# Reordering the first attention of a two-layer gated cross-attention kernel: who copies which half of the queries, and when TensorE does the weighted values

## The chip, the cores and the metric

The kernel runs on one NeuronCore of a Trainium2 chip. The metric is the device time of one execution in microseconds (us). The engines are TensorE (PE in the profile, its weight loads PEld), VectorE (DVE), ScalarE (ACT), GpSimd (POOL) and SyncE (SP, which issues the DMAs). They run on their own and meet through semaphores.

## The reference, cut to what matters

The reference is two layers of cross-attention and expert feed-forward. The change touches the first cross-attention alone: 2 batches of 512 tokens, 16 heads of 64 values, 154 keys.

```python
q = layernorm(hidden_states @ Wq, by head); k = layernorm(encoder @ Wk, by head); v = encoder @ Wv
scores = jnp.einsum('bhnd,bhmd->bhnm', q, k) * scale
attn = jax.nn.softmax(scores, axis=-1)
out = jnp.einsum('bhnm,bhmd->bhnd', attn, v)
x = x + tanh(g) * (out.reshape(B, N, INNER) @ Wo + bo)
```

## The kernel before, in words

**Groups and halves.** The 16 heads of a batch are taken four at a time: a group is four heads of one batch with all its 512 tokens, so there are eight groups, 0 to 7. Queries are kept as a high and a low float16 part, 128 values per token and head, and must be turned round: `queries_in(g, half)` (its matmuls at L413) turns two heads of group g, eight 128x128 transposes into one PSUM bank; `queries_out(eng, g, half)` copies that bank into the tile `qT`. Half 0 is heads 0 and 1, half 1 is heads 2 and 3. Both halves go through bank 5 (group 0's half 1 alone has bank 4), so that half 1 may be turned only when half 0 is copied, and half 0 of the next group only when half 1 is copied. ScalarE copies half 0 (L501) and VectorE half 1 (L503).

**The steps of a group.** `scores_for_max(g, j)` (L377) multiplies head j's queries by the 154 keys, in two pieces of two token tiles each, into banks 0 and 1. VectorE takes the maxima out of each piece (L546), and a bank may be written again when its maxima are out. After the fourth head VectorE turns the maxima (L554) and SyncE puts them into a spare row of `qT` with four DMAs (L508). `scores(g, n)` (L391; the tail of 26 keys of all four heads, the fourth in order, at L396) then forms the scores with the maximum taken off, in five slots, into banks 2 and 3 in turn: slot n waits until slot n-2 has been read. ScalarE reads each slot twice with an exponential (L521 to float32, L524 to float16), GpSimd subtracts the two (L534) for the low part. `summed(g)` (L423, L426) adds up the exponentials and `times_values(g, half)` (L436, L439) multiplies them by the values, two halves. VectorE's `weighted(g)` turns the sums, takes reciprocals, turns them back (L560 to L563) and multiplies each half (L566). `projected` (L446) multiplies by Wo.

**The order.** Each engine runs one list in program order. The loop in `attention_pe` runs iteration `it` from -2 to 8 and interleaves three groups: scores of group `it`, the maxima of group `it`+1, the sums and weighted values of group `it`-1, and the queries and first head of group `it`+2. TensorE's order in an iteration before the change is: scores 0, maxima 1, scores 1, maxima 2, scores 2, maxima 3, sums, scores 3 (the tail), values half 0, scores 4, queries half 0, values half 1, queries half 1, maxima of head 0. VectorE's: maxima 1 to 3, the turn of the maxima, `weighted`, the query copy, maxima of head 0. ScalarE's: the five pairs of exponentials, the query copy.

**The entry.** Before the loop the projections run in jobs; VectorE normalises each query tile in two halves (L1020, semaphore `s_qn`), ScalarE takes high parts (L1343, L1350, L1356), GpSimd low parts (L1206, L1215, the latter ending in `s_kl`). At L1492 TensorE waits until all eight query tiles are normalised, since the last tile's projection lies in banks 2 and 3, which the scores will use. At L512 ScalarE waits for all of `s_kl` before anything of the attention, because its exponentials go over the memory from which GpSimd takes the keys' low parts.

Of the kernel before, what the change touches and what calls it, by code (L numbers as in the profile page):

```python
# [31 lines left out]
T = B * TB  # L32
# [23 lines left out]
def build(nc, x_d, out_d, rows_d, ident_d, tri_d, ctx_d, wq_d, wk_d, wv_d, wo_d, cols_d, fmq_d,  # L56
          wgate_d, wdown_d, wrouter_d, fcw_d, wr_d, w1_d, b1_d, w2_d, b2_d):
    with ExitStack() as ctx:
# [289 lines left out]
        def groups():  # L348


            return range(-2, GT + 1)
# [13 lines left out]
        def attention_pe(pe):  # L365
            def scores_for_max(g, j):
                i, b, h = where(g, j)
                if j == 0:
                    pe.wait_ge(s_qea, g + 1)
                if j == 2:  # L370
                    pe.wait_ge(s_qed, g + 1)
                for half in range(2):
                    if i:
                        pe.wait_ge(s_mx, 2 * (i - 1) + half + 1)
                    for u in range(2):
                        t = 2 * half + u
                        last = pe.matmul(ps[:, half, u * M:u * M + M], qT[:, g % 3, j, t * P:t * P + P],  # L377
                                         kT[:, 0, b, h, 0:M], start=True, stop=True)
                    last.then_inc(s_s1, 1)
# [21 lines left out]
            def queries_in(g, half):  # L401
                if g % NG == 0 and half == 0:
                    pe.wait_ge(s_ql, TB * (g // NG + 1))
                    pe.wait_ge(s_kl, NG * (g // NG + 1))
                if g and half:
                    pe.wait_ge(s_qea, g + 1)
                elif g:
                    pe.wait_ge(s_qed, g)
                o = ps[:, q_bank(g, half), :].bitcast(F16)
                for u in range(2):  # L410
                    h = G * (g % NG) + 2 * half + u
                    for t in range(TB):
                        last = pe.transpose(o[:, u * N + t * P:u * N + t * P + P],  # L413
                                            q_stack[:, TB * (g // NG) + t, h, :], ident16[:])
                last.then_inc(s_qt, 1)
# [35 lines left out]
            for it in groups():  # L451
                ahead, now, behind = 0 <= it + 1 < GT, 0 <= it < GT, 0 <= it - 1 < GT
                if now:
                    scores(it, 0)
# [10 lines left out]
                if behind:  # L465
                    summed(it - 1)
                if now:
                    scores(it, 3)
                if behind:
                    times_values(it - 1, 0)  # L470
                if now:
                    scores(it, 4)
                if it + 2 < GT:
                    queries_in(it + 2, 0)
                if behind:
                    times_values(it - 1, 1)
                if it + 2 < GT:
                    queries_in(it + 2, 1)
                    scores_for_max(it + 2, 0)
                if it in (GT - 2, GT - 1):  # L480
# [15 lines left out]
        def queries_out(eng, g, half):  # L496
            o = ps[:, q_bank(g, half), :].bitcast(F16).rearrange("p (u n) -> p u n", u=2)
            dst = qT[:, g % 3, 2 * half:2 * half + 2, :]
            eng.wait_ge(s_qt, 2 * g + half + 1)
            if half == 0:  # L500
                eng.activation(dst, o, ACT.Copy).then_inc(s_qea, 1)  # L501
# [9 lines left out]
        def attention_act(act):  # L511
            act.wait_ge(s_kl, GT)  # L512
            for it in groups():
                for n in range(SL):
                    if not 0 <= it < GT:
# [9 lines left out]
                if it + 2 < GT:  # L525
                    queries_out(act, it + 2, 0)

# [10 lines left out]
        def attention_dve(dve, link, midway):  # L538
# [30 lines left out]
            for it in groups():  # L569
# [5 lines left out]
                if it + 2 < GT:  # L575
                    queries_out(dve, it + 2, 1)
                    maxima(it + 2, (0,))
# [852 lines left out]
        def _(pe):  # L1430
# [60 lines left out]
            keys_transposed(GT - 1)  # L1491
            pe.wait_ge(s_qn, 2 * T)  # L1492
            pe.wait_ge(s_kf, GT)
# [184 lines left out]
```

## Time and profile before

| what | value |
|---|---|
| median of three runs | 407.11 us (404.04 to 408.2) |
| the profiled execution's own time | 408.36 us |
| its span in the profile | 406.5 us, 5775 instructions |
| busy: PE, DVE, ACT, POOL | 317.6, 245.0, 174.8, 172.9 us |

The profiled execution is one of those at the upper end; its span is what the trace covers, 1.9 us less than its own time. A timeline row gives the start from the beginning of the span, the time from the first start to the last end of the instructions merged into it, and in brackets how long the engine had stood idle before it and who released it. Matmuls overlap each other, so the time that a step takes of TensorE is read from its start to the start of the next step, and not from its duration. The first attention runs from about 77 to 185 us.

### The profile page before, as it was taken

The numbers are of one execution on the slowest core, as the hardware profiler recorded it, in microseconds if no ns is written. First come the engines' busy times: TensorE is split into PE (matmuls) and PEld (weight loads), VectorE is DVE, ScalarE is ACT, GpSimd is POOL, SyncE is SP. The second block draws the span as 40 slices with busy tenths as digits, with TensorE's granted clock in tenths as the row PEclk, the third lists the DMA queues.
The fourth block names the chain that finished last, engine by engine and source line by source line (L and its number), as shares of the span: only waits on it lengthen the run. The fifth ranks groups of instructions, "written<-read, shape, count | busy, mean of one in ns | idle before, by whom it ended". The sixth has DMA issues, their size and how long they took to land.

```text
span 406.5 us, 5775 instructions
## 1 busy us (share of the span) xinstructions
PE 317.6 (78%) x1960; PEld 165.1 (41%) x1960; DVE 245.0 (60%) x619; ACT 174.8 (43%) x343; POOL 172.9 (43%) x197
## 2 busy tenths in 40 slices
PE   1979979557989999994899469999999853079940
PEld 0334434334433345473464234333335442068730
DVE  5895885653777775346368945457666657136631
ACT  2355955726666664503629030245553311056600
POOL 6613853925557655794024420022321402513343
PEclk9996996756999999997689976699999965569965
DMA  8500000400000000002000000011122000131022
GB/s 251 183 1 0 2 0 1 168 0 2 1 2 2 3 0 2 2 28 78 0 2 0 0 0 3 1 52 54 55 70 88 1 0 8 51 93 27 27 65 84
DMA packets 14443, 14.30 MB, mean 35 GB/s; under 512 B 2760, under 2 KB 10960, under 8 KB 14288
## 3 DMA queue, kind: packets, MB, share of 16 engines
q1 hardware_dynamic: 13904, 12.90, 10.0%
q0 software_dynamic: 512, 1.05, 0.9%
q8 instruction: 16, 0.26, 0.3%
q14 instruction: 11, 0.09, 0.1%
HBM read 10.83 MB, written 3.01 MB: 34 GB/s over the span
## 4 chain that ended last, share of the span: by engine, by line
PE 54%; POOL 14%; DVE 13%; issue 8%; ACT 5%; DMA 4%; SPq 1%; POOLq 0%; ACTq 0%; DVEq 0%
PE ps L606 8%; PE ps L1544 6%; POOL el L534 6%; PE ps L1438 4%; PE ps L446 4%; PE ps L1587 3%; PE ps L1452 3%; PE ps L1599 2%; PE ps L615 2%; PE ps L624 2%; PE ps L594 2%; PE ps L640 2%; PE ps L635 2%; PE ps L645 2%; POOL sorted_tokens L1278 2%
## 5 line engine op out<-in xcount | busy, mean ns | idle before, releaser
L534 POOL TENSOR_TENSOR el<-e,eh 128x512 f16<-128x512 f32 x40 | 45.9, 1158 | 38.0 <-ACT eh L524 37.7
L720 DVE TENSOR_REDUCE qT<-ps 128x2 f32<-128x308 f32 x64 | 28.0, 472 | 30.8 <-PE ps L606 30.8
L1270 POOL TENSOR_TENSOR big<-stage,big 128x512 f16<-128x512 f32 x16 | 18.5, 1179 | 62.0 <-ACT big L1404 62.0
L521 ACT ACTIVATE e<-ps 128x512 f32<-128x512 f32 x40 | 24.0, 599 | 33.0 <-PE ps L391 26.4
L606 PE MATMUL ps<-kT,big 64*128 64x308 f32 x128 | 34.2, 527 | 1.8 <-DVE qT L720 1.8
L546 DVE TENSOR_REDUCE mx<-ps 128x2 f16<-128x308 f32 x64 | 27.8, 479 | 5.7 <-PE ps L377 4.7
L606 PEld LDWEIGHTS ps<-kT,big 64*128 64x128 f32 x128 | 15.4, 205 | 27.6 <-DVE qT L720 20.2
L1438 PE MATMUL ps<-stage,ctxT 128*128 128x512 f32 x48 | 24.7, 664 | 0.1
L377 PE MATMUL ps<-kT,qT 128*128 128x154 f16 x128 | 19.8, 263 | 5.9 <-DVE mx L546 3.3
L1544 PE MATMUL ps<-big,work 128*128 128x512 f16 x96 | 22.9, 400 | 1.7 <-DVE work L1051 1.7
L524 ACT ACTIVATE eh<-ps 128x512 f16<-128x512 f32 x40 | 23.9, 597 | 0.0
L1206 POOL TENSOR_TENSOR big<-work,big 128x252 f16<-128x252 f32 x32 | 20.2, 666 | 7.3 <-ACT big L1343 7.2
L1260 POOL TENSOR_TENSOR work<-work 128x512 f32<-128x512 f32 (+2 forms) x12 | 9.8, 819 | 31.3 <-DVE work L1070 30.7
L391 PE MATMUL ps<-qT,kT 128*128 128x512 f16 x64 | 21.0, 416 | 2.0 <-DMA qT<-mx0T 1.3
L1452 PE MATMUL ps<-ident,work 128*128 128x128 f32 x64 | 16.5, 318 | 6.1 <-POOL work L1170 5.0
L754 PE MATMUL ps<-ident,e 128*128 128x128 f32 x32 | 8.8, 428 | 15.6 <-DVE e L928 15.6
L1424 ACT ACTIVATE stage<-ps,b1s 128x128 f32<-128x128 f32 x60 | 17.2, 371 | 8.3 <-PE ps L1587 8.2
L1438 PE MATMUL ps<-stage,el 128*128 128x512 f32 x32 | 19.4, 736 | 0.5 <-ACT el L762 0.3
L1170 POOL TENSOR_SCALAR kT<-stage 128x512 f16<-128x512 f32 x15 | 9.3, 618 | 24.5 <-ACT stage L1424 24.5
L566 DVE TENSOR_TENSOR work<-ps,big 128x512 f32<-128x512 f32 x16 | 11.0, 691 | 12.4 <-PE ps L439 12.4
L1301 ACT ACTIVATE lnv<-lnv 128x8 f32<-128x8 f32 x4 | 0.8, 208 | 40.4 <-DVE lnv L924 40.4
L1317 ACT ACTIVATE work<-ps 128x512 f32<-128x512 f32 x24 | 13.6, 592 | 10.6 <-PE ps L1438 10.6
(249 smaller groups left out, 707.6 us busy)
## 6 DMA issues: line engine op xcount, KB each, us to landing
stage<-w_in SPq DMA_DIRECT2D x16, 256.0 KB, 2.9
stage<-wdown_in SPq DMA_DIRECT2D x1, 1024.0 KB, 4.8
sorted_tokens<-kT SPq DMA_DIRECT2D x1, 960.0 KB, 7.8
work<-sorted_tokens SPq DMA_DIRECT2D x3, 256.0 KB, 3.3
sorted_outputs<-work SPq DMA_DIRECT2D x3, 256.0 KB, 2.3
stage<-wk_in SPq DMA_DIRECT2D x1, 512.0 KB, 3.5
x<-x_in SPq DMA_DIRECT2D x1, 512.0 KB, 7.2
stage<-wv_in SPq DMA_DIRECT2D x1, 512.0 KB, 8.0
```

The costliest lines, as they stand in the source:

```text
L377: last = pe.matmul(ps[:, half, u * M:u * M + M], qT[:, g % 3, j, t * P:t * P + P], kT[:, 0, b, h, 0:M], start=True, stop=True)
L391: last = pe.matmul(ps[:, s_bank(n), :], kT[:, w, b, h, 0:KA], qT[:, g % 3, slot, :], start=(w == 0), stop=(w == 1))
L521: act.activation(e32[:, slot, :], ps[:, s_bank(i), :], ACT.Exp).then_inc(s_e, 1)
L524: act.activation(eh[:, it % 2, slot, :], ps[:, s_bank(i), :], ACT.Exp).then_inc(s_eh, 1)
L534: pool.tensor_tensor(el[:, g % 2, slot, :], e32[:, slot, :], eh[:, g % 2, slot, :], ALU.subtract).then_inc(s_el, 1)
L546: dve.tensor_reduce(mx0[:, g % 2, 2 * half:2 * half + 2, j], ps[:, half, 0:2 * M].rearrange("p (u m) -> p u m", u=2), AX.X, ALU.max).then_ ...
L606: pe.matmul(ps[:, 6 + u, 0:2 * M], qT1[lo:hi, g, t * P:t * P + P], kb[lo:hi, g, 2 * u:2 * u + 2, 0:M], start=True, stop=True, tile_positio ...
L720: dve.tensor_reduce(mx1[:, g % 2, t, 2 * u:2 * u + 2], ps[:, 6 + u, 0:2 * M].rearrange("p (j m) -> p j m", j=2), AX.X, ALU.max, negate=Tru ...
L1206: last = pool.tensor_tensor(qs[:, t, h:h + G, 1, 0:HD - 1], qn[:, t % 2, h:h + G, 0:HD - 1], qs[:, t, h:h + G, 0, 0:HD - 1], ALU.subtract)
L1438: pe.matmul(pair(n)[:, half, :], x, w[:, half * 512:half * 512 + 512], start=True, stop=True)\
L1452: last = pe.transpose(ps[:, 6 + j // 2, o:o + w], km[0:w, c, h0 + j].rearrange("p a d -> p (a d)"), ident[0:w, 0:w])
L1544: last = pe.matmul(ps[:, 2 * (t % 2) + u, :], hh0[:, c, a, t * P:(t + 1) * P], wds[:, w, c, u * 512:u * 512 + 512], start=(n == 0), stop=( ...
```

## The change

The wait of L512 moves into iteration 0, ahead of the first exponential, and the wait of L1492 is lowered by one query tile and made whole in iteration 0, ahead of the first scores. VectorE now copies half 0 and ScalarE half 1, with the waits exchanged to match. In TensorE's order the first half of the weighted values goes ahead of scores 3 and the second half behind it; the queries' half 0 goes ahead of scores 4, and the maxima of head 0 go ahead of the queries' half 1. The new order is: scores 0, maxima 1, scores 1, maxima 2, scores 2, maxima 3, sums, values half 0, scores 3, values half 1, queries half 0, scores 4, maxima of head 0, queries half 1. No instruction is added or left out.

```diff
--- before.py
+++ after.py
@@ -366,9 +366,9 @@
             def scores_for_max(g, j):
                 i, b, h = where(g, j)
                 if j == 0:
+                    pe.wait_ge(s_qed, g + 1)
+                if j == 2:
                     pe.wait_ge(s_qea, g + 1)
-                if j == 2:
-                    pe.wait_ge(s_qed, g + 1)
                 for half in range(2):
                     if i:
                         pe.wait_ge(s_mx, 2 * (i - 1) + half + 1)
@@ -403,9 +403,9 @@
                     pe.wait_ge(s_ql, TB * (g // NG + 1))
                     pe.wait_ge(s_kl, NG * (g // NG + 1))
                 if g and half:
-                    pe.wait_ge(s_qea, g + 1)
+                    pe.wait_ge(s_qed, g + 1)
                 elif g:
-                    pe.wait_ge(s_qed, g)
+                    pe.wait_ge(s_qea, g)
                 o = ps[:, q_bank(g, half), :].bitcast(F16)
                 for u in range(2):
                     h = G * (g % NG) + 2 * half + u
@@ -450,6 +450,8 @@
 
             for it in groups():
                 ahead, now, behind = 0 <= it + 1 < GT, 0 <= it < GT, 0 <= it - 1 < GT
+                if it == 0:
+                    pe.wait_ge(s_qn, 2 * T)
                 if now:
                     scores(it, 0)
                 if ahead:
@@ -464,19 +466,18 @@
                     scores_for_max(it + 1, 3)
                 if behind:
                     summed(it - 1)
+                    times_values(it - 1, 0)
                 if now:
                     scores(it, 3)
                 if behind:
-                    times_values(it - 1, 0)
+                    times_values(it - 1, 1)
+                if it + 2 < GT:
+                    queries_in(it + 2, 0)
                 if now:
                     scores(it, 4)
                 if it + 2 < GT:
-                    queries_in(it + 2, 0)
-                if behind:
-                    times_values(it - 1, 1)
-                if it + 2 < GT:
+                    scores_for_max(it + 2, 0)
                     queries_in(it + 2, 1)
-                    scores_for_max(it + 2, 0)
                 if it in (GT - 2, GT - 1):
                     pe.wait_ge(s_qea, GT)
                     pe.wait_ge(s_qed, GT)
@@ -497,7 +498,7 @@
             o = ps[:, q_bank(g, half), :].bitcast(F16).rearrange("p (u n) -> p u n", u=2)
             dst = qT[:, g % 3, 2 * half:2 * half + 2, :]
             eng.wait_ge(s_qt, 2 * g + half + 1)
-            if half == 0:
+            if half == 1:
                 eng.activation(dst, o, ACT.Copy).then_inc(s_qea, 1)
             else:
                 eng.tensor_copy(dst, o).then_inc(s_qed, 1)
@@ -509,8 +510,9 @@
                              mx0T[R1 * q:R1 * q + G, g % 2, :].rearrange("p (t n) -> p t n", n=R1)).then_inc(s_md, 16)
 
         def attention_act(act):
-            act.wait_ge(s_kl, GT)
             for it in groups():
+                if it == 0:
+                    act.wait_ge(s_kl, GT)
                 for n in range(SL):
                     if not 0 <= it < GT:
                         continue
@@ -523,7 +525,7 @@
                         act.wait_ge(s_pv, 3 * (it - 1))
                     act.activation(eh[:, it % 2, slot, :], ps[:, s_bank(i), :], ACT.Exp).then_inc(s_eh, 1)
                 if it + 2 < GT:
-                    queries_out(act, it + 2, 0)
+                    queries_out(act, it + 2, 1)
 
         def attention_pool(pool, beside):
             for g in range(GT):
@@ -573,7 +575,7 @@
                 if 0 <= it - 1 < GT:
                     weighted(it - 1)
                 if it + 2 < GT:
-                    queries_out(dve, it + 2, 1)
+                    queries_out(dve, it + 2, 0)
                     maxima(it + 2, (0,))
                 if it == GT - 1:
                     midway()
@@ -1489,7 +1491,7 @@
                 if what in "qv" and job_of(what, i) in KTJOB:
                     keys_transposed(KTJOB.index(job_of(what, i)))
             keys_transposed(GT - 1)
-            pe.wait_ge(s_qn, 2 * T)
+            pe.wait_ge(s_qn, 2 * T - 2)
             pe.wait_ge(s_kf, GT)
             pe.wait_ge(s_ones, 2)
             pe.wait_ge(s_vz0, 3 + G)
```

## Rows read from the trace of the kernel before

**Rows 1.** The page: TensorE's granted clock, tenths of full, 40 slices of 10.16 us.
```profile
PEclk9996996756999999997689976699999965569965
```

**Rows 2.** Busy time by stretch, two iterations: length, five engines busy, clock, DMA share, GB/s.
```profile
101.10:111.10 10.00, 9.78 (x89) 4.12 (x88) 7.21 (x15) 6.24 (x11) 5.74 (x5) 0.90 0.01 1
111.10:121.00 9.90, 9.13 (x92) 3.85 (x89) 7.46 (x15) 6.24 (x11) 5.74 (x5) 1.00 0.01 2
```

**Rows 3.** Timeline of TensorE, iteration 2: start, us, line, tiles, shape, [idle before <-releaser].
```profile
121.06 0.59 PE L391 MATMUL ps<-qT,kT 128*128 128x512 f16 x2
...
124.61 0.40 PE L423 MATMUL ps<-eh,ones 128*32 128x512 f16 x4
...
125.70 0.61 PE L396 MATMUL ps<-qT,kT 128*32 128x512 f16 x8
...
126.14 0.60 PE L436 MATMUL ps<-eh,va 128*32 128x512 f16 x8
...
127.55 0.59 PE L391 MATMUL ps<-qT,kT 128*128 128x512 f16 x2
...
130.24 0.62 PE L413 MATMUL ps<-ident,big 128*128 128x128 f16 x8
...
130.69 0.43 PE L377 MATMUL ps<-kT,qT 128*128 128x154 f16 x4
...
130.96 0.59 PE L391 MATMUL ps<-qT,kT 128*128 128x512 f16 x2
```

**Rows 4.** Timeline of VectorE, the same iteration, and one later pair of products.
```profile
121.00 0.69 DVE L503 COPY qT<-ps 128x1024 f16<-128x1024 f16 x1
...
121.61 3.60 DVE L546 TENSOR_REDUCE mx<-ps 128x2 f16<-128x308 f32 x8
...
127.82 0.69 DVE L566 TENSOR_TENSOR work<-ps,big 128x512 f32<-128x512 f32 x1 [0.27 <-PE ps L439]
...
130.15 0.69 DVE L566 TENSOR_TENSOR work<-ps,big 128x512 f32<-128x512 f32 x1 [1.63 <-PE ps L439]
...
177.47 1.29 DVE L566 TENSOR_TENSOR work<-ps,big 128x512 f32<-128x512 f32 x2
```

**Rows 5.** Timeline of ScalarE, the same iteration.
```profile
128.18 0.60 ACT L521 ACTIVATE e<-ps 128x512 f32<-128x512 f32 x1 [0.73 <-PE ps L391]
...
128.68 0.59 ACT L524 ACTIVATE eh<-ps 128x512 f16<-128x512 f32 x1
...
129.15 1.03 ACT L501 ACTIVATE qT<-ps 128x1024 f16<-128x1024 f16 x1
```

**Rows 6.** Timeline of TensorE, the first attention's entry and one row of its end.
```profile
79.25 1.89 PE L413 MATMUL ps<-ident,big 128*128 128x128 f16 x16 [2.79 <-DVE work L1020]
...
82.93 0.70 PE L377 MATMUL ps<-kT,qT 128*128 128x154 f16 x4 [1.78 <-ACT qT L501]
...
85.05 0.74 PE L377 MATMUL ps<-kT,qT 128*128 128x154 f16 x4 [0.28 <-DVE mx L546]
...
91.67 1.03 PE L391 MATMUL ps<-qT,kT 128*128 128x512 f16 x2 [1.28 <-DMA qT<-mx0T]
...
101.13 1.06 PE L391 MATMUL ps<-qT,kT 128*128 128x512 f16 x2
...
159.19 3.73 PE L446 MATMUL ps<-stage,work 128*128 128x128 f32 x32
```

**Rows 7.** Timelines of VectorE (first three rows) and ScalarE (last two), the entry.
```profile
77.91 1.29 DVE L1020 TENSOR_TENSOR work<-ps,eh 128x512 f32<-128x512 f32 x2
...
87.43 0.31 DVE L554 STREAM_TRANSPOSE mx0T<-mx 128x128 f16<-128x128 f16 x1
...
96.64 0.31 DVE L554 STREAM_TRANSPOSE mx0T<-mx 128x128 f16<-128x128 f16 x1
...
76.82 0.78 ACT L1350 ACTIVATE e<-ps,coc 128x640 f32<-128x640 f32 x1
...
81.85 1.02 ACT L501 ACTIVATE qT<-ps 128x1024 f16<-128x1024 f16 x1 [1.57 <-POOL kT L1215]
```

## Prediction

> **What bounds the kernel now.** I read the page's clock line first, to see where TensorE runs at which rate, then the table by stretch for the attention loop, then the timelines of the three engines through one iteration, and the entry last. The clock line shows slices below 9 tenths around 70 to 100 us and 9 in the eight slices after them [rows 1]: the entry runs largely at the lower level, the loop at the upper one. The table shows an iteration of 9.9 us in which TensorE is busy for 9.13 us at a granted clock of 1.00, VectorE for 7.46 and ScalarE for 6.24 [rows 2]. That looks like TensorE's bound, but it isn't: its steps, each taken where nothing holds it, add up to less. Scores 0.44 (125.70 to 126.14) five times, maxima 0.27 (130.69 to 130.96) four times, queries 0.45 (130.24 to 130.69) twice, sums 1.09 (124.61 to 125.70), values 1.41 (126.14 to 127.55) twice [rows 3]: 2.20 + 1.08 + 0.90 + 1.09 + 2.82 = 8.09 us. The other 1.8 us are waits.
>
> The period comes from a ring through three engines, followed start to start [rows 3 to 5]. VectorE's copy of half 1 at 121.00 takes 0.61 until the maxima start at 121.61; six of the eight, 3.60 / 8 = 0.45 each, 2.70; the last maxima piece until the sums start 0.30 (124.31 to 124.61); sums 1.09; tail scores 0.44; values half 0 1.41; scores until the exponential starts 0.63 (127.55 to 128.18); the two exponentials 0.50 and 0.47; ScalarE's copy of half 0 until TensorE turns half 1 1.09 (129.15 to 130.24); that turn until VectorE's next copy 0.66, a copy that follows it at 130.90. Sum 9.90, the period. So the slow link is that half 0 is copied on ScalarE behind ten exponentials, with half 1 waiting for the bank.
>
> **The change part by part: the loop.** Nothing is added: 8 + 8 copies stay, 0.69 us on VectorE and 1.03 on ScalarE each [rows 4, 5], and the bank keeps them one behind the other. What changes is the ring. I split the new period at the sums.
>
> From scores 0 to the sums it was 124.61 - 121.06 = 3.55 us [rows 3]. In the new order half 1 is turned right before scores 0, 0.45 ahead. ScalarE's copy starts 0.66 after the turn starts (as VectorE's does now), so at +0.21. Behind it in ScalarE's queue wait the exponentials of the new slot 0: they start when the copy lets them, 1.03 less the 0.10 by which neighbouring ScalarE instructions overlap (128.18 to 128.68 is 0.50 for a duration of 0.60) [rows 5], at +1.14; the second at +1.64; it ends at +2.23 (0.59), and 0.06 later TensorE may write slot 2 over it, +2.29. Slot 2 takes 0.44, the fourth head's maxima 0.27: sums at +3.00. That is 0.55 earlier. VectorE's six remaining maxima are not late for it: head 0's were started ahead of scores 0.
>
> From the sums to the next scores 0 it was 130.96 - 124.61 = 6.35 us [rows 3]. Now: sums 1.09, values half 0 1.41, tail scores 0.44; then the second half's values until VectorE's second product starts, 1.68 as for the first half today (126.14 to 127.82); product until the next VectorE instruction 0.60 (two in 1.29 us, of 0.69 each); copy of half 0 and its hand-over 0.69 + 0.06; maxima of head 0 0.27; half 1's turn 0.45 [rows 3, 4]. Sum 6.69, 0.34 longer. The stall moves: VectorE's second product no longer stands idle for 1.63 us [rows 4], and TensorE instead stands before the maxima of head 0 until the copy is there, with half 1's turn and scores 0 queued behind. What is cost at nothing there is the turn of half 0 and scores 4 (0.89 us), which lie beside the product and the copy.
>
> So a full iteration takes 3.00 + 6.69 = 9.69 in place of 9.90, a gain of 0.21. The copy's hand-over is the unknown: from nothing (0.69 off, if VectorE reached it early) to a whole product more (0.69 on, if it queued behind one), which bounds the period at 9.0 and 10.4; I take 9.69, built from the nearest rows. Iterations 2 to 5 are full: 4 x 0.21 = 0.84. Iteration 6 has the earlier sums but turns no queries: 0.55. Iteration 1 has the longer second part, and its first part is bound by TensorE at the low clock either way: -0.34. Iteration 7 keeps its length: slot 4 starts later by one half of the values, and its low part is ready some 0.59 + 1.1 + 1.2 = 2.9 us after its start, behind the projection that takes 3.57 of the 3.73 us shown [rows 6]; without that cover it would cost 1.4.
>
> **The entry.** TensorE waits until 79.25 for the last query tile, and then turns sixteen blocks in 1.89 us; ScalarE's copy waits until 81.85 for GpSimd's key tails, and the first maxima start at 82.93 [rows 6, 7]. After the change TensorE waits for the tile before, and then for the last keys' copy, which ends at 76.82 + 0.78 = 77.60 [rows 7]; eight blocks (1.89 / 2 = 0.95) are done by 78.6. VectorE's list comes to its copy only behind the last tile's products, 77.91 + 1.29 = 79.20 [rows 7]. Copy 0.69, hand-over 0.06: first maxima at 79.95, 2.98 earlier. At the low clock they take 0.54, twice 0.27; half 1's turn then starts at 80.49, ScalarE's copy at 81.5 (0.95 + 0.06), and it is no longer held for the key tails; 1.03 + 0.06 later, at 82.6, the third head starts. From there to the turned maxima it is 87.43 - 85.05 = 2.38 today [rows 6, 7]: 84.98, 2.45 earlier. The rest of the way (DMAs of SyncE, whose queue holds nothing else) is 91.67 - 87.43 = 4.24 [rows 6, 7], so scores 0 of group 0 start 2.45 earlier; the two moved waits are long over by then (79.20 and 81.85). Iteration 0 ends earlier by a little more: the maxima of group 1 are turned at 96.64 - 2.45 = 94.19, land at 98.43, and scores of group 1 start there in place of 101.13 [rows 6], 2.70 earlier.
>
> **The sum.** 2.70 - 0.34 + 0.84 + 0.55 = 3.75. Iteration 1's clock is not sure to be the same, so I take 3.6. The profiled execution's own 408.36 becomes 404.8; that execution stands 1.25 above the median, and the median 407.11 becomes 403.5. What follows the attention is a chain through layer norm and experts and moves along whole.
>
> **The rivals.** *Only the entry gains.* If TensorE's stop before head 0's maxima is 0.2 to 0.5 longer than my 9.69 says (VectorE reaches the copy late because its maxima are spread out by TensorE's own stops), the loop's 0.84 goes and -0.34 + 0.55 stays: 2.70 + 0.2 = 2.9, less up to 4 x 0.3: 1.7 to 2.9, some 404.7. For it: VectorE is busy for 7.46 of 9.9 us [rows 2] and now stands twice in the ring. Against: its second product now has 1.63 us of idle before it [rows 4].
>
> *More than forecast.* Iteration 1 ran at a granted clock of 0.90 and took about 10.0 us against 9.9 [rows 2]; if the earlier start lets TensorE be at the full rate from scores 0 of group 1, the first part of it is shorter by some 0.5 to 1 us, and the copy may come cheaper than a row says: 4.6 to 6, around 402.
>
> *Slower: the clock falls in the loop.* The new order gives TensorE two stops in each iteration, for the second exponential and for the copy. Should the granted clock go below 1.00 there, 8.09 us of work stretch: at clock c the iteration is 8.09 / c + 1.6. The entry's gain is used up when five iterations lose 0.7 each, at 10.6 us: c = 0.90. Half of each iteration at the lower level (c = 0.75) makes 12.4, 12.5 us lost in five and 10 in all: 417. Against it: the stops in an iteration are 9.69 - 8.09 = 1.6 us together, fewer than the 1.8 of today, at which the clock reads 1.00, and iteration 1 at 0.90 took only some 0.1 us more than the next [rows 2]. The Trainium skill, page "TensorE: Matmul & The Clock Gate", section "A second HAM failure mode: psum-queue depth-cycling", says that short stops of TensorE between groups of matmuls, made by cycling through PSUM banks, can set the clock swinging between its levels; by that rule this rival would hold; the trace of today's loop, with 1.8 us of stops in each iteration at 1.00, does not show it.
>
> **How the numbers follow.** Forecast (both parts, gain 2.6 to 4.8; 402.3 to 404.5) 0.60; only the entry 0.18; more 0.14; slower 0.08. A change within 1% (4.1 us) is about what a measurement of this kernel can't tell from none; the three runs before lie 4.2 apart. Of the forecast's 0.60 I put 0.22 beyond 4.1. Faster 0.22 + 0.14 = 0.36; same 0.38 + 0.18 = 0.56; slower 0.08. The range takes in the entry alone at its low end (1.1 gained, 406.0) and the rival with more (6.1 gained, 401.0).
>
> **What would show it.** Right: scores 0 of group 0 start near 89.2 and of group 1 near 98.4; periods of 9.7 from iteration 2; ScalarE's copy directly ahead of an exponential with no idle between; VectorE's idle before the second product about 0.9 us in place of 1.63; TensorE stopped some 0.7 us before the maxima of head 0. Wrong: a period at or above 9.9, first maxima later than 81, or a granted clock under 1.00 in iterations 2 to 6.

## The result and the profile after

| | before | after |
|---|---|---|
| median of 20 runs each, us | 407.34 | 402.89 |
| lowest and highest, us | 403.62, 408.64 | 400.86, 409.97 |
| ratio of the times | 1 | 0.9917 [0.9892, 0.9943] |
| profiled execution, us | 408.36 | 403.81 |
| end of the last query tile's products (E), us | 79.20 | 77.11 |
| first sums of the attention, after E | 25.62 | 23.17 |
| sums to sums, five intervals | 9.90 each | 10.62, then 9.78 four times |
| end of the attention's last projection, after E | 105.75 | 103.56 |

The change takes off 0.83% by the ratio and 4.45 us by the medians. Medians are of all runs; the ratios, here and below, leave out runs more than 1.5% above the fastest of their kernel, such as the 409.97. The table counts from E, where VectorE ends the last query tile's weighting, because the program up to there is the same in both kernels, but for TensorE's first turn, and its time varies from one execution to the next. The last line is called the attention's length below: 2.19 us less.

E itself came 2.09 us earlier. The first instruction that the change moves starts at 75.61 in after, and most of the difference was there long before it. VectorE's products of the first query tile start 0.07 apart in the two kernels (31.75 and 31.68), those of the second 39.12 - 37.48 = 1.64 apart. Between 30 and 40 us the granted clock reads 0.66 in before and 1.00 in after. By stretch, before and then after (columns as in the table by stretch below):

```profile
30.00:40.00 10.00, 9.05 (x23) 4.35 (x24) 5.63 (x16) 4.78 (x8) 3.34 (x5) 0.66 0.00 0
30.00:40.00 10.00, 9.11 (x33) 4.93 (x34) 7.86 (x19) 7.11 (x14) 5.62 (x9) 1.00 0.00 0
```

VectorE's products of the second query tile, before and then after:

```profile
39.12 1.29 DVE L1020 TENSOR_TENSOR work<-ps,eh 128x512 f32<-128x512 f32 x2
37.48 1.29 DVE L1022 TENSOR_TENSOR work<-ps,eh 128x512 f32<-128x512 f32 x2
```

The sections below come back to E.

The granted clock on the page of after; it answers to [rows 1]:

```profile
PEclk9999998558999999996699875799999965569965
```

The table by stretch of after: length, busy time of TensorE, of its weight load, of VectorE, ScalarE and GpSimd, granted clock (1.00 is the upper of its two levels, 0.50 the lower), DMA share, GB/s. The last row is an iteration, answering to [rows 2]; the three ahead of it are the stretch in which iteration 1 reaches its sums:

```profile
97.00:99.00 2.00, 1.90 (x13) 0.93 (x13) 1.23 (x3) 1.45 (x4) 0.29 (x1) 0.93 0.00 0
99.00:101.00 2.00, 2.00 (x14) 0.69 (x12) 1.38 (x4) 1.70 (x4) 1.98 (x2) 0.50 0.00 0
101.00:103.00 2.00, 2.00 (x19) 0.40 (x16) 1.00 (x2) 0.00 (x0) 1.16 (x1) 0.72 0.01 1
107.84:117.62 9.78, 8.98 (x91) 3.92 (x89) 7.45 (x16) 6.13 (x11) 5.70 (x6) 1.00 0.01 2
```

The iteration is 0.12 shorter than 9.90 at the same clock, and the engines' busy times hardly moved: busy shares don't show what happened. The timeline of TensorE in after does; it answers to [rows 6] (down to 102.20) and [rows 3] (from 120.68). Lines past L500 have moved by one or two:

```profile
75.61 1.01 PE L413 MATMUL ps<-ident,big 128*128 128x128 f16 x8 [1.47 <-issue]
77.76 0.70 PE L377 MATMUL ps<-kT,qT 128*128 128x154 f16 x4 [1.14 <-DVE qT L504]
...
87.15 1.01 PE L391 MATMUL ps<-qT,kT 128*128 128x512 f16 x2 [1.70 <-DMA qT<-mx0T]
...
96.91 0.60 PE L391 MATMUL ps<-qT,kT 128*128 128x512 f16 x2 [2.48 <-DMA qT<-mx0T]
...
100.28 0.62 PE L423 MATMUL ps<-eh,ones 128*32 128x512 f16 x4
...
102.20 0.62 PE L436 MATMUL ps<-eh,va 128*32 128x512 f16 x8
...
120.68 0.40 PE L423 MATMUL ps<-eh,ones 128*32 128x512 f16 x4
...
121.76 0.61 PE L436 MATMUL ps<-eh,va 128*32 128x512 f16 x8
...
123.28 0.61 PE L396 MATMUL ps<-qT,kT 128*32 128x512 f16 x8
123.72 0.60 PE L436 MATMUL ps<-eh,va 128*32 128x512 f16 x8
...
126.68 0.44 PE L377 MATMUL ps<-kT,qT 128*128 128x154 f16 x4 [0.51 <-DVE qT L504]
126.95 0.61 PE L413 MATMUL ps<-ident,big 128*128 128x128 f16 x8
127.40 0.59 PE L391 MATMUL ps<-qT,kT 128*128 128x512 f16 x2
...
129.66 0.60 PE L391 MATMUL ps<-qT,kT 128*128 128x512 f16 x2 [0.26 <-ACT eh L526]
...
130.46 0.40 PE L423 MATMUL ps<-eh,ones 128*32 128x512 f16 x4
```

The timeline of VectorE in after: two turned maxima of the entry, and the second product and the copy of the same iteration (for [rows 4] and [rows 7]):

```profile
82.82 0.31 DVE L556 STREAM_TRANSPOSE mx0T<-mx 128x128 f16<-128x128 f16 x1
...
92.09 0.31 DVE L556 STREAM_TRANSPOSE mx0T<-mx 128x128 f16<-128x128 f16 x1
...
125.33 0.69 DVE L568 TENSOR_TENSOR work<-ps,big 128x512 f32<-128x512 f32 x1 [0.99 <-PE ps L439]
125.94 0.68 DVE L504 COPY qT<-ps 128x1024 f16<-128x1024 f16 x1
```

The timeline of ScalarE in after, the same iteration (for [rows 5]):

```profile
127.60 1.02 ACT L502 ACTIVATE qT<-ps 128x1024 f16<-128x1024 f16 x1 [0.31 <-PE ps L413]
128.52 0.59 ACT L523 ACTIVATE e<-ps 128x512 f32<-128x512 f32 x1
129.00 0.60 ACT L526 ACTIVATE eh<-ps 128x512 f16<-128x512 f32 x1
```

The new ring is in these rows. VectorE's second product no longer waits for 1.63 but for 0.99, its copy comes right behind it, TensorE stands 0.51 for that copy at 126.68 (forecast about 0.7), and then turns half 1 for ScalarE, whose copy at 127.60 has two exponentials behind it. The stop has moved to where the prediction put it.

The entry has changed too: scores 0 of group 0 come 10.04 after E instead of 12.47, but TensorE then stands 2.48 for the DMAs before scores 0 of group 1 (96.91). Before the change it had no stop at that step, but one of 2.11 just ahead of it, before half 1's turn, for ScalarE's copy:

```profile
99.79 1.03 PE L413 MATMUL ps<-ident,big 128*128 128x128 f16 x8 [2.11 <-ACT qT L501]
```

So one stop has taken another's place. Behind the new one the clock reads 0.93 and then 0.50, and the sums take 102.20 - 100.28 = 1.92 in place of the 1.09 of [rows 3]. That is the first interval's 10.62.

### The profile page after: what moved, and what is told of

The parts are those of the page before. It is cut to its first block, busy times and chain, and to the rows that moved or that the text cites. A ratio compares the mean times of both kernels' runs of the same rounds, so it can differ in the third digit from the quotient of the medians.

```text
span 401.9 us, 5776 instructions
## 1 busy us (share of the span) xinstructions
PE 311.8 (78%) x1960; PEld 163.6 (41%) x1960; DVE 247.4 (62%) x619; ACT 173.9 (43%) x343; POOL 172.9 (43%) x197
## 3 DMA queue, kind: packets, MB, share of 16 engines
q0 software_dynamic: 512, 1.05, 0.8%
## 4 chain that ended last, share of the span: by engine, by line
PE 52%; DVE 15%; POOL 11%; issue 9%; ACT 5%; DMA 4%; SPq 1%; POOLq 0%; ACTq 0%; DVEq 0%
PE ps L608 8%; POOL el L536 6%; PE ps L1546 6%; PE ps L446 4%; PE ps L1589 3%; PE ps L1440 3%; PE ps L1601 2%; PE ps L617 2%; PE ps L626 2%; PE ps L596 2%; PE ps L642 2%; PE ps L637 2%; PE ps L647 2%; PE ps L391 2%; POOL sorted_tokens L1280 2%
## 5 line engine op out<-in xcount | busy, mean ns | idle before, releaser
L377 PE MATMUL ps<-kT,qT 128*128 128x154 f16 x128 | 17.9, 260 | 6.0 <-DVE qT L504 4.8
L1454 PE MATMUL ps<-ident,work 128*128 128x128 f32 x64 | 15.2, 297 | 6.3 <-POOL work L1172 5.0
L377 PEld LDWEIGHTS ps<-kT,qT 128*128 128x128 f16 x128 | 10.5, 108 | 19.7 <-DVE qT L504 8.3
L1280 POOL DMA_INDIRECT sorted_tokens<-e,slots_i x8 | 8.0, 1004 | 23.6 <-DVE slots_i L1115 21.5
L708 ACT ACTIVATE eh<-ps 128x512 f32<-128x512 f32 x16 | 8.2, 602 | 22.0 <-PE ps L617 22.0
```

## The experiments

Runs x1 to x4 shared one chip and 29 runs of the kernel before (median 406.92 us), x5 to x8 another and 17 (406.72), x9 to x11 a third. "Clock 0" is the mean granted clock from scores 0 of group 0 to the first sums. All times in us; where a time isn't used the field is empty.

| run | median (runs) | ratio | E | group 0 after E | clock 0 | first sums after E | first interval, the others | attention |
|---|---|---|---|---|---|---|---|---|
| before | | | 79.20 | 12.47 | 0.69 | 25.62 | 9.90, 9.90 | 105.75 |
| x9, before | 406.74 (1) | | 79.85 | 11.87 | 0.86 | 23.80 | 9.90, 9.90 | 103.94 |
| x10, before | 408.19 (1) | | 80.91 | 11.86 | 0.86 | 23.78 | 9.90, 9.90 | 103.91 |
| after | | | 77.11 | 10.04 | 0.76 | 23.17 | 10.62, 9.78 | 103.56 |
| x1, after | 403.47 (12) | 0.9931 [0.989, 0.9972] | 77.54 | 10.04 | 0.75 | 23.46 | 10.55, 9.78 | 103.79 |
| x11, after | 405.35 (1) | | 81.56 | 10.04 | 0.80 | 22.67 | 9.78, 9.78 | 102.23 |
| x2, waits only | 404.17 (12) | 0.991 [0.9873, 0.9947] | 79.04 | 10.87 | 0.68 | 24.24 | 9.89, 9.90 | 104.37 |
| x3, after with old waits | 404.11 (12) | 0.9927 [0.9894, 0.9959] | 77.85 | 11.31 | 0.78 | 24.23 | 9.78, 9.78 | 103.79 |
| x4, turn ahead | 402.45 (6) | 0.9888 [0.984, 0.9935] | 81.43 | | 0.79 | 22.68 | 9.37, 9.37 | 100.60 |
| x8, turn ahead | 402.28 (6) | 0.988 [0.9837, 0.9923] | 77.67 | | 0.77 | 22.88 | 10.19, 9.36 | 101.60 |
| x5, copies only | 408.06 (10) | 1.0032 [0.9998, 1.0066] | 78.16 | | 0.76 | 23.05 | 10.76, 10.76 | 107.47 |
| x6, order only | 420.35 (4) | 1.0312 [1.0254, 1.037] | 78.45 | | | 23.71 | 11.86 to 12.88 | 117.13 |
| x7, maxima ahead | 398.54 (6) | 0.977 [0.9733, 0.9806] | 81.16 | | 0.91 | 19.21 | 9.36, 9.36 | 97.10 |

By the times alone the changed kernel (0.9931 on its chip), the waits alone (0.991) and the loop alone (0.9927) can't be told apart; which part gives what is read from the profiles.

**The changed kernel again (x1).** No edit.

> The changed kernel once more, for a second profile and a second time on one chip with the others. The ring's theory: iterations 2 to 5 again 9.78 us each, the fall of 9.90 that the first profile showed, since nothing in the ring depends on the clock's phase; the time from the last query tile's products to scores 0 of group 0 again about 11.3 us (13.8 before). Iteration 1 may come out anywhere from 10.0 to 10.9 us, by where the low clock falls in it, and the time before the attention may move by 2 us. A rival, that the loop gains nothing and the gain is chance ahead of the attention: the time comes out within 1 us of the kernel before.

It repeats: 0.9931, attention 103.79, intervals of 9.78, and the first one again long (10.55). The 11.3 that was expected to group 0 counts from the start of the last products, 1.29 ahead of E: 10.04 + 1.29 = 11.33.

**The waits alone (x2).** The kernel before with the two moved waits and nothing else:

```diff
+                if it == 0:
+                    pe.wait_ge(s_qn, 2 * T)
...
-            act.wait_ge(s_kl, GT)
             for it in groups():
+                if it == 0:
+                    act.wait_ge(s_kl, GT)
...
-            pe.wait_ge(s_qn, 2 * T)
+            pe.wait_ge(s_qn, 2 * T - 2)
```

> The order and the copies of before, with the two waits moved alone. Ring: iterations 2 to 5 at 9.90 us as before. ScalarE copies half 0 when it has done the last tile's high part, 1.6 us earlier than before, and the first maxima start as much earlier; half 1 is not late. Gain 1.6 us, time 0.4% below before. Rival, that the moved waits are the whole of the entry's 2.4 us: gain 2.4 us, 0.6% below before.

Against the profile that the prediction used, group 0 starts 12.47 - 10.87 = 1.60 earlier, as expected, and the loop keeps 9.90; against the two later profiles of before (x9 and x10 below) it is 1.00. Against the profile of before that has the same clock in iteration 0 (0.69, here 0.68), the first sums come 1.38 earlier and the attention is 1.38 shorter. The time gained more than the expected 0.4%: 0.9% by the ratio.

**The loop alone (x3).** The changed kernel with the old waits:

```diff
-                if it == 0:
-                    pe.wait_ge(s_qn, 2 * T)
...
+            act.wait_ge(s_kl, GT)
             for it in groups():
-                if it == 0:
-                    act.wait_ge(s_kl, GT)
...
-            pe.wait_ge(s_qn, 2 * T - 2)
+            pe.wait_ge(s_qn, 2 * T)
```

> The changed order and copies, with the two waits where they were. Ring: iterations 2 to 5 at 9.78 us; the entry keeps what the exchange of the copies brings, since VectorE copies half 0 and is not held for the keys' low parts: first maxima at 81.0 in place of 82.9 on the scale of before, and after half 1's turn at the low clock some 1.4 us left at scores 0 of group 0, so 1.0 us later than in the changed kernel. Time 1.0 us above the changed kernel's. Rival, that the moved waits are all of the entry: 2.4 us above it.

The timeline of TensorE in x3, two successive sums:

```profile
111.86 0.40 PE L423 MATMUL ps<-eh,ones 128*32 128x512 f16 x4
...
121.65 0.40 PE L423 MATMUL ps<-eh,ones 128*32 128x512 f16 x4
```

The intervals are 9.78 without the waits: the loop's gain belongs to the exchange and the order. Group 0 starts at 11.31, 1.27 later than in after (1.0 was expected) and still 1.16 earlier than in before, or 0.56 earlier than in x9 and x10, so the exchange shortens the entry too, since half 0 is copied by VectorE and not by the engine that waits for the key tails.

**The copies exchanged, old order (x5).** The kernel before with the copies exchanged and the waits to match:

```diff
                 if j == 0:
-                    pe.wait_ge(s_qea, g + 1)
+                    pe.wait_ge(s_qed, g + 1)
...
-            if half == 0:
+            if half == 1:
                 eng.activation(dst, o, ACT.Copy).then_inc(s_qea, 1)
...
-                    queries_out(act, it + 2, 0)
+                    queries_out(act, it + 2, 1)
...
-                    queries_out(dve, it + 2, 1)
+                    queries_out(dve, it + 2, 0)
```

> The kernel before with the copies exchanged and nothing else. Ring: VectorE's copy of half 0 then stands behind its second product, and half 1's turn and the maxima of head 0 stand behind the copy: from the sums to the next scores 0 it is 1.09 + 0.44 + 1.41 + 0.44 + 0.45 + 1.61 + 0.61 + 0.74 + 0.45 + 0.27 = 7.51 us (6.35 before), and from scores 0 to the sums 3.05 (3.55 before). Iterations 2 to 5 at 10.5 us instead of 9.90. The entry is some 1.8 us earlier by the exchange alone. From the last query tile's products to the end of the attention about 106 us (105.75 before), the time within 1 us of before. Rival, TensorE's own work sets the period: 9.9 us, and with the earlier entry 1.8 us below before.

The timeline of TensorE in x5, the step at which it stops in each iteration and what follows:

```profile
129.60 0.62 PE L413 MATMUL ps<-ident,big 128*128 128x128 f16 x8 [1.38 <-DVE qT L503]
130.06 0.43 PE L377 MATMUL ps<-kT,qT 128*128 128x154 f16 x4
```

With the same instructions the period is 10.76 (10.5 was expected), 0.86 longer than before and 0.98 longer than after. VectorE's copy waits behind the second product, the bank is released only then, and half 1's turn stands 1.38 with the whole next iteration behind it. Without the new order the exchange makes the loop longer; the faster entry (first sums at 23.05) is eaten up, and the time can't be told from that of before (1.0032 [0.9998, 1.0066]).

**The order alone (x6).** The kernel before with the new order of TensorE, except that half 1's turn stays ahead of the maxima of head 0, and the copies as they were:

```diff
                 if behind:
                     summed(it - 1)
+                    times_values(it - 1, 0)
                 if now:
                     scores(it, 3)
                 if behind:
-                    times_values(it - 1, 0)
-                if now:
-                    scores(it, 4)
+                    times_values(it - 1, 1)
                 if it + 2 < GT:
                     queries_in(it + 2, 0)
-                if behind:
-                    times_values(it - 1, 1)
+                if now:
+                    scores(it, 4)
```

> The kernel before with the changed order of the values, of half 0's turn and of scores 4, and the copies as they were. Ring: ScalarE's copy of half 0 stands behind the exponentials of slot 4, which now start one half of the values and a turn later: 1.09 + 1.52 + 0.44 + 1.41 + 0.45 + 0.63 + 0.97 + 1.09 + 0.66 + 0.61 + 2.70 + 0.30 = 11.87 us in iterations 2 to 5 instead of 9.90; the attention some 8 to 10 us longer, the time 2% above before. Rival, TensorE's own work sets the period: 9.9 us and the time of before.

The timeline of TensorE in x6:

```profile
119.58 0.59 PE L391 MATMUL ps<-qT,kT 128*128 128x512 f16 x2
122.27 0.62 PE L413 MATMUL ps<-ident,big 128*128 128x128 f16 x8 [2.10 <-ACT qT L500]
...
132.45 0.59 PE L391 MATMUL ps<-qT,kT 128*128 128x512 f16 x2
135.14 0.62 PE L413 MATMUL ps<-ident,big 128*128 128x128 f16 x8 [2.09 <-ACT qT L500]
```

The table by stretch of x6, columns as above:

```profile
120.00:124.00 4.00, 1.49 (x15) 0.83 (x14) 1.10 (x4) 2.38 (x4) 1.42 (x2) 1.00 0.00 0
124.00:126.00 2.00, 1.93 (x10) 1.12 (x11) 1.32 (x4) 0.93 (x3) 1.15 (x1) 0.54 0.00 0
126.00:127.50 1.50, 1.50 (x8) 0.71 (x6) 0.97 (x3) 1.22 (x3) 0.56 (x1) 0.50 0.00 0
127.50:133.00 5.50, 5.50 (x59) 1.97 (x58) 4.15 (x8) 1.82 (x4) 2.78 (x3) 0.99 0.02 4
133.00:140.00 7.00, 4.26 (x40) 1.96 (x40) 4.08 (x9) 4.99 (x9) 5.81 (x6) 1.00 0.00 0
```

Half 0's turn is now early, but scores 4's exponentials and ScalarE's copy stand in the way: TensorE waits 2.10 for that copy. The period was expected at 11.87; it is 11.86 in the one interval that ran at full clock, and 12.52 to 12.88 in four, where the clock fell behind the stop to its lower level (0.54 and 0.50 after 124.00). Those four are 3.4 longer together, most of what lies between the expected 2% and the measured 3.1%. So neither of these two parts of the loop's edit is worth anything alone: 10.76 and 11.86, against 9.78 for the whole edit. Its third part, the maxima of head 0 ahead of half 1's turn, was not run by itself.

**Half 0's turn ahead of the second half's values (x4, and again as x8).** If the ring sets the period and not TensorE's work, it must get shorter when the turn and the copy leave it. The changed kernel with TensorE's order changed once more, and VectorE's copy ahead of its second product:

```diff
-                if behind:
-                    times_values(it - 1, 1)
                 if it + 2 < GT:
                     queries_in(it + 2, 0)
                 if now:
                     scores(it, 4)
+                if behind:
+                    times_values(it - 1, 1)
...
+                    if half:
+                        between()
...
+                def copied():
+                    if it + 2 < GT:
+                        queries_out(dve, it + 2, 0)
...
-                    weighted(it - 1)
+                    weighted(it - 1, copied)
+                else:
+                    copied()
...
-                    queries_out(dve, it + 2, 0)
```

> The changed kernel with half 0's turn and scores 4 ahead of the second half's values, and VectorE's copy of half 0 ahead of its second product. Ring: the copy then lies beside the second half's values. From the sums to the next scores 0: 1.08 + 1.52 + 0.44 + 0.45 + 0.44 + 1.41 + 0.27 + 0.45 = 6.06 us in place of 6.72; VectorE's second product then sits ahead of head 0's maxima and costs up to 0.1 in the first part, 3.06 to 3.15. Iterations 2 to 5 at 9.15 to 9.25 us, 0.55 less than in the changed kernel, and iteration 1 too: 2.2 to 2.8 us below the changed kernel's time, 1.5% below before. Rival, that TensorE's own work with what it loses between matmuls sets the period: it does the same work, 9.78 us and the changed kernel's time.

The timeline of TensorE in x4:

```profile
126.97 0.61 PE L436 MATMUL ps<-eh,va 128*32 128x512 f16 x8
...
128.40 0.43 PE L377 MATMUL ps<-kT,qT 128*128 128x154 f16 x4
```

The timeline of VectorE in x4:

```profile
126.65 0.69 DVE L504 COPY qT<-ps 128x1024 f16<-128x1024 f16 x1
128.59 0.69 DVE L570 TENSOR_TENSOR work<-ps,big 128x512 f32<-128x512 f32 x1 [1.25 <-PE ps L439]
```

The copy is done at 127.34, and the maxima of head 0 at 128.40 have no stop before them. The period falls to 9.37 with the same work; expected were 9.15 to 9.25, so the direction is right and the size 0.1 to 0.2 short. The time is 402.45, 1.0 below x1's, where 2.2 to 2.8 was expected, although the attention is 3.2 shorter than x1's (100.60 for 103.79); the mean granted clock of its runs is also lower, 0.862 for 0.867.

> The kernel with half 0's turn ahead once more, beside the one with the maxima ahead: iterations 2 to 5 again 9.37 us, about 1 us below the changed kernel's 403 us. If iteration 1's clock falls on the sums this time, iteration 1 is 0.8 us longer than the 9.37 seen.

x8 repeats 9.36, but with a first interval of 10.19, 0.8 longer, where the clock had fallen on the sums again. Whether that happens differs between executions of one kernel: x4 stood 2.20 before scores 0 of group 1 and the clock stayed, x8 stood 2.27 and it fell.

```profile
97.16 0.60 PE L391 MATMUL ps<-qT,kT 128*128 128x512 f16 x2 [2.27 <-DMA qT<-mx0T]
```

**The kernel before and the changed one once more (x9, x10, x11).** No edits; they ask how far the entry of one profile can be trusted.

> The kernel before, a second profile. From the last query tile's products to the end of the attention it took 105.75 us in the first, and the changed kernel 103.6 and 103.8, 2 us less, where the times differ by 2.8 to 4.5. If the rest is the place of the low clock in iterations 0 and 1, this length comes out longer than 105.75 here, up to 107.5; iterations 2 to 5 stay at 9.90 us. Rival, that the rest is chance ahead of the attention: 105.75 again, and the products end anywhere from 77 to 81 us.

> As the second profile of the kernel before: 105.75 to 107.5 us from the last query tile's products to the end of the attention if the clock's place in the entry matters, 105.75 if it is chance ahead of the attention; iterations 2 to 5 at 9.90 us.

> The changed kernel, a third profile: iterations 2 to 5 at 9.78 us. Iteration 1 at 9.8 us if the low clock misses its sums, 10.6 if it falls on them as in the two before; the length from the last query tile's products to the end of the attention 102.9 or 103.7 us with it.

The timeline of ScalarE in x9, the row that answers to the last of [rows 7]:

```profile
81.89 1.02 ACT L501 ACTIVATE qT<-ps 128x1024 f16<-128x1024 f16 x1 [0.96 <-POOL kT L1215]
```

The timeline of TensorE in x9:

```profile
91.72 1.04 PE L391 MATMUL ps<-qT,kT 128*128 128x512 f16 x2 [1.28 <-DMA qT<-mx0T]
...
100.44 0.60 PE L391 MATMUL ps<-qT,kT 128*128 128x512 f16 x2 [0.18 <-DMA qT<-mx0T]
```

The timeline of TensorE in x11:

```profile
91.60 1.01 PE L391 MATMUL ps<-qT,kT 128*128 128x512 f16 x2 [1.70 <-DMA qT<-mx0T]
...
101.32 0.60 PE L391 MATMUL ps<-qT,kT 128*128 128x512 f16 x2 [2.27 <-DMA qT<-mx0T]
...
104.23 0.40 PE L423 MATMUL ps<-eh,ones 128*32 128x512 f16 x4
...
105.31 0.62 PE L436 MATMUL ps<-eh,va 128*32 128x512 f16 x8
```

Neither reading that was expected of x9 and x10 came true: the attention is neither 105.75 nor longer, but 103.94 and 103.91. The profile of before on which the prediction stands had a long entry. ScalarE waited 1.57 there for GpSimd's key tails, 0.96 in the two others, and iteration 0 ran at a mean clock of 0.69, not 0.86: behind its stop of 2.11 the clock fell to 0.50, behind theirs of 1.82 it did not. Against x9 and x10 the changed kernel (x11) gains 11.87 - 10.04 = 1.83 at group 0. At group 1 it gains 0.83 (100.44 - 79.85 = 20.59 against 101.32 - 81.56 = 19.76), since the maxima are turned 1.56 earlier (at 96.54 and 96.39) but take 4.78 instead of 4.05 through the DMAs, for which TensorE stands 2.27; at the first sums it gains 1.12. Five intervals of 0.12 make it 1.7 in the attention, which is 102.23 (102.9 was expected).

**A faster version (x7).** The stop before group 1's scores (2.48 in after, 2.27 in x11, 2.20 in x4) is what the entry lost: the maxima of group 1, which are sent on by DMA, stand one by one behind iteration 0's scores. x4 with two of them ahead of scores 0, and the last right behind it:

```diff
+                if it == 0:
+                    scores_for_max(1, 1)
+                    scores_for_max(1, 2)
                 if now:
                     scores(it, 0)
                 if ahead:
-                    scores_for_max(it + 1, 1)
+                    scores_for_max(it + 1, 3 if it == 0 else 1)
...
-                if ahead:
+                if ahead and it:
```

> As the kernel with half 0's turn ahead (9.37 us an iteration there), and in iteration 0 alone the maxima of group 1's heads 1 and 2 go ahead of scores 0 and those of head 3 right behind them, in the time that TensorE stands still for the DMAs. Theory: the stop before scores 0 of group 1 (2.2 us there) is the way of the turned maxima through SyncE; the maxima are turned 2.9 us earlier, scores of group 1 start some 2.5 to 2.9 us earlier, and the stop falls to about 0.5 us, after which the clock does not fall in iteration 1. From the last query tile's products to the end of the attention some 98 us (100.6 there); time 2 to 3 us below that kernel's. Rival, that the stop is TensorE's slow clock and not the DMAs: the same time as that kernel's.

The timeline of TensorE in x7:

```profile
91.20 1.01 PE L391 MATMUL ps<-qT,kT 128*128 128x512 f16 x2
...
97.47 0.60 PE L391 MATMUL ps<-qT,kT 128*128 128x512 f16 x2 [0.15 <-DMA qT<-mx0T]
```

The maxima now run while group 0's own DMAs are under way. The stop is 0.15, group 0 to group 1 takes 6.27 instead of 9.76 (96.91 - 87.15), the clock in this stretch is 0.87 (0.91 up to the first sums), and the first interval is 9.36. From E to scores 0 of group 1 it is 16.31, in x4 19.77. Of the 3.46 between them 2.74 are the earlier turn of the maxima (2.9 was expected) and 0.72 a shorter way through the DMAs, 4.06 for 4.78. The attention is 97.10 long (98 was expected), and the time 398.54, ratio 0.977 [0.9733, 0.9806]: 3.7 below x8 on the same chip, where 2 to 3 was expected, and better than both kernels.

## Why the prediction was right, and where it was not

The time was forecast at 403.5, with a range of 401.0 to 406.0, and is 402.89. The gain of 0.83% is within 1%, to which the prediction gave its highest chance, 0.56. By the attention's length alone the forecast gained too much: 3.6 for a measured 2.2, or 1.7 between the third profiles.

**What bounds the kernel: right, and shown.** The ring through three engines sets the period, not TensorE's 9.13 busy us of 9.90. Five kernels with the same work in the loop have periods of 9.37 (x4), 9.78, 9.90, 10.76 (x5) and 11.86 (x6).

**The period: right, 9.78 for 9.69.** From scores 0 to the sums 130.46 - 127.40 = 3.06, forecast 3.00; the exponential at +1.12 (1.14), slot 2 written at +2.26 (2.29); the fourth head's maxima then hold TensorE 0.36 rather than 0.27. From the sums to the next scores 0 127.40 - 120.68 = 6.72, forecast 6.69: the first half of the values took 1.52 for 1.41, and the second product started 1.61 behind the second half's values, not 1.68. The copy, taken at 0.69 + 0.06 between bounds of nothing and a product more, took 126.68 - 125.94 = 0.74. The two misses of some 0.1 cost 0.09 per interval, 0.4 in all: from an expected gain of 1.05 in five intervals it became 0.6.

**The entry: right against the profile used, mis-sized against the kernel.** Group 0's scores came 2.43 earlier (forecast 2.45): 1.60 by the waits alone (x2) and 1.16 by the exchange alone (x3), which overlap. "Scores of group 1 start 2.70 earlier" failed: it was 2.13 (96.91 - 77.11 = 19.80 for 21.93), since the DMA way, taken at 4.24, was 96.91 - 92.09 = 4.82 there (87.15 - 82.82 = 4.33 for group 0). In all thirteen profiles this way took 4.05 to 4.33 where TensorE waited for it and only the four DMAs ran (17 ways), and 4.38 to 5.05 where a packet of a queue of kind "instruction" also fell between 92 and 102 us (six ways, all to group 1). The queues of after from 92.09 to 96.91 have that packet:

```profile
q14 instruction: 1, 0.01, 0.7%
```

No run moved the packet alone, so that it makes the way longer is likely but not shown. Against the second and third profile of before group 1 gains 0.83. The step at fault is the base: a wait for GpSimd and a low clock that one execution showed were counted as the kernel's own.

**Iteration 1: wrong in size.** Forecast was 0.34 longer; it was 96.91 to 107.84 = 10.93 for 10.04, 0.89 longer. The prediction named its clock as not sure, and this is where it bit: 0.50 on the sums. In x11 the sums take 105.31 - 104.23 = 1.08, the first interval is 9.78, and iteration 1 takes 110.95 - 101.32 = 9.63.

**The end: right.** From the last sums to the end of the attention both kernels take 11.33 (105.75 - 94.42 and 103.56 - 92.23).

**The sum.** Forecast 2.70 + 5 x 0.21 = 3.75, taken as 3.6. Against the profile shown: first sums 2.45 earlier, four intervals of 0.12, one 0.72 longer: 2.2; so in this execution the loop's five intervals together lost 0.24, and all of the gain is the entry's. Third profiles: 1.12 + 0.58 = 1.7. The medians gained 4.45 and, beside x1, 3.45. So some 1 to 3 us of the measured gain don't lie in the attention's length. Time less E less attention is 223.4, 223.0 and 223.4 in the profiles of before and 223.1, 223.2 and 221.6 in those of after, so it isn't behind the attention to that extent; E ranges from 77.1 to 81.6 in kernels that are the same up to it (79.2, 79.9, 80.9 before; 77.1, 77.5, 81.6 after). The kernels tried alone say the same: x2 and x3 gain 0.9% and 0.7% by the ratios with attentions of 104.37 and 103.79, hardly outside the 103.91 to 105.75 of before. The mean granted clock was taken in every execution. Over the runs that the ratios count it averages 0.858 before (45 runs beside x1 to x8) and 0.867 after (31, those of x1 with them); the mean times are 3.5 apart, and the time falls by about 1.9 us for each 0.01 of clock. A straight line for each kernel, both with this slope, puts the changed kernel 1.9 us below at the same clock (95% interval 1.4 to 2.5), about what the attention gains; the other 1.6 go with the clock. Why the clock reads higher over the changed kernel is not shown: all six profiles are of executions with 0.849 to 0.861, three profiles on each side can't say whether the change moves E's mean, and no run was made for it. That the forecast's number fits better than its terms is partly luck.

**The rivals.** *Only the entry gains* falls by its cause, since the loop gives 0.12 per interval with the waits undone (x3); by size the attention's 1.7 to 2.2 is in its range of 1.7 to 2.9. *More* falls: the attention gained at most 2.2, and iteration 1 became slower in two of three profiles. *Slower, the clock falls in the loop* did not happen: 1.00 in iterations 2 to 6. TensorE's idle time in an iteration is 9.90 - 9.13 = 0.77 before and 9.78 - 8.98 = 0.80 after; the 1.8 and 1.6 that the prediction calls stops also hold what the steps take beyond their shortest. But x6 shows that the clock can fall. The Trainium skill, page "TensorE: Matmul & The Clock Gate", section "A second HAM failure mode: psum-queue depth-cycling", says that frequent short stops between groups of matmuls, in a kernel that cycles through PSUM banks, can make the clock swing between its levels. The loop of x6 swings (stops of 2.10, four long intervals out of five), and those of after (stops of 0.51 and 0.26) and x5 (1.38) do not.

## What to carry to other kernels

Follow a software pipeline start to start around its ring, through every engine's queue, instead of comparing busy shares: with TensorE 92% busy there were still 0.5 us of 9.9 to be had from a reordering that adds no work. Exchanging which engine does a step helps only when what is queued behind the step is moved with it; the exchange and the order alone each made the period longer, 10.76 and 11.86 for 9.90. Take the terms of a one-off stretch (an entry, a first iteration) from more than one profile, and look at what the next transfer waits for: here sending group 1's maxima earlier shortened the attention by more (100.60 to 97.10) than the whole change did.

## What the runs showed of the hardware

- Stops of 2.10 us in each iteration of x6 were followed by a fall of the granted clock to the lower level (0.50) in four iterations and not in the fifth (1.00 after the stop at 135.14, with the same instructions). Behind the stops of 1.38 in x5 it read 1.00 throughout.
- In the entry, the length of the stop before group 1 does not settle it. The clock fell behind stops of 2.11 (before, x2), 2.27 (x8), 2.48 (after) and 2.63 (x1), and stayed at 1.00 behind stops of 1.82 (x9, x10), 2.11 (x6), 2.20 (x4), 2.27 (x11) and 2.28 (x3).
- The same way from VectorE's turned maxima through four small DMAs to the waiting matmul took 4.05 to 4.33 us when nothing else ran on the DMA queues, and 4.38 to 5.05 us in the six cases with one instruction packet beside it.
- The stretch ahead of the attention, the same program in all kernels, ended between 77.1 and 81.6 us. It ended at 77.1 and 77.5 in the two profiles of the changed kernel in which the clock read 1.00 in every 10 us up to 60, and at 79.2 and later in the four others of the two kernels, where it read 0.59 to 0.83 between 30 and 40.
